# First stage of a graph layer: edge casts on ScalarE, a shorter code formula, product blocks emptied one by one, maxima ahead of the code transposes

## The edit

In the first stage the casts of the edge lists go from VectorE to ScalarE. The code is formed with fewer steps: the shift by 7 and the multiplication by the window's width become one shift by 6 and a mask, the fifteen subtractions of the window's first destination become one with a broadcast operand, and the clamped distance goes into the code with one multiply-add less. The low part of the source gets room of its own, apart from that of the clamped distance. The four blocks of Wv Wo are scaled and reduced one by one, between other steps, instead of four and then one reduction; the product with the root's diagonal runs ahead of them. The maxima over the partitions come before the code transposes, which now go two by two with one ScalarE copy for both. Tiles 0 and 1 of x are loaded and their moments taken in the first stage. The high part of Wv Wo goes from VectorE to ScalarE, and the two parts of M go in slices into the second stage's loop.

```diff
...
         t_code = regionZ[0:PW, 3072:3072 + NE].rearrange("p (r e) -> p r e", r=NT)
         t_far = regionZ[0:PW, 3072 + NE:3072 + 2 * NE].rearrange("p (r e) -> p r e", r=NT)
-        t_low = t_far
+        t_low = regionA[0:PW, 0:NE].rearrange("p (r e) -> p r e", r=NT)
         tables = regionZ[0:PW, 3072 + 2 * NE:3072 + 4 * NE].bitcast(I32).rearrange("p (r v e) -> p r v e", r=NT, v=2)
         t_src, t_dst = tables[:, :, 0, :], tables[:, :, 1, :]
...
         XR = 4
-        xin = [z32(at, D) for at in (3072, 3072 + D, 3072 + 4 * NE, 3072 + 4 * NE + D)]
+        xin = [z32(at, D) for at in (3072 + 4 * NE, 3072 + 4 * NE + D, 3072, 3072 + D)]
         norm_x = [sem(f"norm_x_loaded{b}") for b in range(XR)]
         oneblock = z32(5632, P)
 
...
+        def moments(dve, t):
+            b = t % 2
+            dve.wait_ge(norm_x[t % XR], t // XR * 16 + 16)
+            dve.bn_stats(stats[:, b], xin[t % XR]).then_inc(norm_moments, 1)
+            dve.wait_ge(norm_moments, t * 2 + 1)
+            dve.bn_aggr(xaggr[:, t], stats[:, b]).then_inc(norm_moments, 1)
+            dve.wait_ge(norm_moments, t * 2 + 2)
+            dve.tensor_scalar(veps[:, b:b + 1], xaggr[:, t, 1:2], EPS, None, ALU.add).then_inc(norm_var, 1)
+
+        def root_of_variance(pool, t):
+            pool.wait_ge(norm_var, t + 1)
+            pool.tensor_tensor(xrstd[:, t:t + 1], veps[:, t % 2:t % 2 + 1], half[:, 0:1], ALU.pow).then_inc(norm_rstd, 1)
 
         counted = {}
 
@@ -292,18 +318,26 @@
                 with nc.allow_non_contiguous_dma(reason="four vectors of 512 words down the partitions"):
                     for r, name in enumerate(("bq", "bk", "bv", "var")):
                         sp.dma_start(bcols[:, r], w[name].rearrange("(k p) -> p k", p=P)).then_inc(cols_loaded, 16)
-                for i, name in ((WQ, "Wq"), (WK, "Wk"), (WV, "Wv"), (WO, "Wo"), (W1, "W1"), (W2, "W2"), (WF, "Wf")):
+                def weight(i, name):
                     sp.dma_start(wraw[:, i], w[name].rearrange("(k p) n -> p k n", p=P)).then_inc(wsem[i], 16)
+
+                for i, name in ((WQ, "Wq"), (WK, "Wk"), (WV, "Wv")):
+                    weight(i, name)
                 for r, name in ((BO, "bo"), (MEAN, "mean"), (SCALE, "scale"), (BIAS, "bias")):
                     sp.dma_start(mixrows[:, r], w[name].rearrange("(a n) -> a n", a=1).to_broadcast([P, D])
                                  ).then_inc(mixrows_loaded, 16)
+                for i, name in ((WO, "Wo"), (W1, "W1"), (W2, "W2"), (WF, "Wf")):
+                    weight(i, name)
+                sp.wait_ge(prep_found, 2)
+                for b in range(2):
+                    sp.dma_start(xin[b], x_t[b]).then_inc(norm_x[b], 16)
                 for r, name in ((B1, "b1"), (G1, "g1"), (BE1, "be1"), (B2, "b2"), (G2, "g2"), (BE2, "be2")):
                     sp.dma_start(rows[:, r], w[name].rearrange("(a n) -> a n", a=1).to_broadcast([P, D])
                                  ).then_inc(rows_loaded, 16)
 
 
                 sp.wait_ge(prep_turned, NJ)
-                for b in range(XR):
+                for b in range(2, XR):
                     sp.dma_start(xin[b], x_t[b]).then_inc(norm_x[b], 16)
 
             @block.gpsimd
@@ -341,6 +375,8 @@
                         in_=edges.rearrange("c v e -> c (v e)"),
                         in_offset=bass.IndirectOffsetOnAxis(ap=chunki[0:PW, g:g + 1], axis=0),
                     ).then_inc(prep_gathered, 16)
+                for t in range(2):
+                    root_of_variance(pool, t)
 
             @block.tensor
             def _(pe):
@@ -362,6 +398,12 @@
                                         start=(i == 0), stop=(i == K - 1))
                     ins.then_inc(weights_made, 1)
 
+                pe.wait_ge(weights_diag, 2)
+                pe.wait_ge(weights_out, K)
+                for k in range(K):
+                    ins = pe.matmul(ps[:, 0, k * P:(k + 1) * P], onesq, vardiag[:, k], start=True, stop=True)
+                ins.then_inc(weights_made, 1)
+
                 pe.wait_ge(wsem[WO], 16)
                 for a in range(K):
                     for i in range(K):
@@ -369,19 +411,7 @@
                                         start=(i == 0), stop=(i == K - 1))
                     ins.then_inc(weights_made, 1)
 
-
                 pe.wait_ge(weights_diag, 1)
-                pe.wait_ge(weights_out, K)
-                for k in range(K):
-                    ins = pe.matmul(ps[:, 0, k * P:(k + 1) * P], onesq, vardiag[:, k], start=True, stop=True)
-                ins.then_inc(weights_made, 1)
-                pe.wait_ge(weights_rep, 1)
-                for i in range(K):
-                    ins = pe.matmul(ps[:, 1, :], rep[BK][:, i], wt[:, WQ, i, :], start=(i == 0), stop=(i == K - 1))
-                ins.then_inc(weights_made, 1)
-                for i in range(K):
-                    ins = pe.matmul(ps[:, 2, :], rep[BV][:, i], wraw[:, WO, i, :], start=(i == 0), stop=(i == K - 1))
-                ins.then_inc(weights_made, 1)
                 for b in range(K):
                     for i in range(K):
                         ins = pe.matmul(ps[:, 3, b:b + 1], wt[:, WK, i, b * P:(b + 1) * P], bcols[:, BQ, i:i + 1],
@@ -390,20 +420,29 @@
                     ins = pe.matmul(ps[:, 3, K:K + 1], rep[BQ][:, i], bcols[:, BK, i:i + 1],
                                     start=(i == 0), stop=(i == K - 1))
                 ins.then_inc(weights_made, 1)
+                for i in range(K):
+                    ins = pe.matmul(ps[:, 1, :], rep[BK][:, i], wt[:, WQ, i, :], start=(i == 0), stop=(i == K - 1))
+                ins.then_inc(weights_made, 1)
+                pe.wait_ge(weights_max, 1)
+                pe.transpose(ps[0:8, 7, 0:P], wide[:], ident[:]).then_inc(weights_all, 1)
+                for i in range(K):
+                    ins = pe.matmul(ps[:, 2, :], rep[BV][:, i], wraw[:, WO, i, :], start=(i == 0), stop=(i == K - 1))
+                ins.then_inc(weights_made, 1)
+                pe.wait_ge(weights_max, 2)
+                pe.matmul(ps[:, 7, P:P + 8], onesq[0:8], maxima[0:8], start=True, stop=True).then_inc(weights_all, 1)
 
                 pe.wait_ge(weights_out, K + 2)
                 pe.wait_ge(prep_coded, 1)
+                pe.wait_ge(prep_cast, 3)
                 for j in range(NJ):
-                    if j >= 2:
-                        pe.wait_ge(prep_kept, j - 1)
+                    pair, half_of = divmod(j, 2)
+                    if pair >= 2:
+                        pe.wait_ge(prep_kept, pair - 1)
                     rows_of = slice(j * P // G, (j + 1) * P // G)
-                    pe.transpose(ps[:, j % 2, 0:PW], t_code[:, rows_of].rearrange("p r e -> p (r e)"), ident[0:PW, 0:PW])
-                    pe.transpose(ps[:, j % 2, P:P + PW], t_low[:, rows_of].rearrange("p r e -> p (r e)"),
+                    at = half_of * 2 * P
+                    pe.transpose(ps[:, pair % 2, at:at + PW], t_code[:, rows_of].rearrange("p r e -> p (r e)"), ident[0:PW, 0:PW])
+                    pe.transpose(ps[:, pair % 2, at + P:at + P + PW], t_low[:, rows_of].rearrange("p r e -> p (r e)"),
                                  ident[0:PW, 0:PW]).then_inc(prep_turned, 1)
-                pe.wait_ge(weights_max, 1)
-                pe.transpose(ps[0:8, 7, 0:P], wide[:], ident[:]).then_inc(weights_all, 1)
-                pe.wait_ge(weights_max, 2)
-                pe.matmul(ps[:, 7, P:P + 8], onesq[0:8], maxima[0:8], start=True, stop=True).then_inc(weights_all, 1)
 
             @block.scalar
             def _(act):
@@ -414,14 +453,27 @@
                 for a in range(K):
                     act.wait_ge(weights_made, a + 1)
                     act.copy(mraw[:, a, :], ps[:, a, :]).then_inc(weights_out, 1)
-                for j in range(NJ):
-                    g, s = divmod(j, SPAN)
-                    act.wait_ge(prep_turned, j + 1)
-                    act.copy(codelow[:, :, s].rearrange("p v (w g) -> p v g w", g=QW)[:, :, g],
-                             ps[:, j % 2, 0:2 * P].rearrange("p (v n) -> p v n", v=2)[:, :, 0:PW]).then_inc(prep_kept, 1)
+                act.wait_ge(prep_gathered, 16 * QW + 16)
+                act.copy(t_dst.bitcast(F32), t_dst).then_inc(prep_cast, 1)
+                act.wait_ge(prep_found, 3)
+                act.copy(t_code, t_code.bitcast(I32)).then_inc(prep_cast, 1)
+                act.wait_ge(prep_found, 4)
+                act.copy(t_low, t_src).then_inc(prep_cast, 1)
+
+                def keep_codes(pair):
+                    n = min(2, NJ - pair * 2)
+                    act.wait_ge(prep_turned, pair * 2 + n)
+                    act.copy(codelow[:, :, 0].rearrange("p v (w g) -> p g v w", g=QW)[:, pair * 2:pair * 2 + n],
+                             ps[:, pair % 2, 0:n * 2 * P].rearrange("p (g v n) -> p g v n", g=n, v=2)[:, :, :, 0:PW]
+                             ).then_inc(prep_kept, 1)
+
+                PAIRS = (NJ + 1) // 2
+                keep_codes(0)
```

(151 more changed lines are left out.)

## What the kernel has to compute

```python
# x: (3750, 512) float32; src, dst: 123750 edges, sorted by dst, the same random edges in both directions plus one loop per node
xn = layernorm(x)
# graph part: two graph convolutions
deg = segment_sum(1, d);  norm = rsqrt(deg[s]) * rsqrt(deg[d])      # self-loops are added once more
h = gelu(layer_norm(segment_sum(norm * (xn @ W1)[s], d) + b1, g1, be1))
h = layer_norm(segment_sum(norm * (h @ W2)[s], d) + b2, g2, be2)
gnn = gelu(h + xn)
# mixing part
q = xn @ Wq + bq;  k = xn @ Wk + bk;  v = xn @ Wv + bv
att = softmax(q @ k.T);  att = att / (1e-9 + att.sum(over rows))
mix = (v * att.sum(over rows)) @ Wo + bo
mix = relu((mix - bn_mean) * rsqrt(bn_var + eps) * bn_scale + bn_bias) + xn
x = x + gnn + mix
# last part: a product in fp8
out = x + fp8_matmul(layernorm(x), Wf)
```

## The kernel as it stood

| what | us |
|---|---|
| median of 3 runs | 1926.95 |
| the profiled execution, its own time | 1926.84 |
| its span in the trace | 1925.1 |
| TensorE busy in the span | 1834.5 (95%) |
| VectorE busy in the span | 1360.2 (71%) |
| ScalarE busy in the span | 807.4 (42%) |
| first stage: VectorE's idle time while the last edges come | 6.05, until 42.16 |
| fifteen rounds of code transposes and copies | 60.37 to 71.31 |
| scales ready on VectorE (last step L536) | 73.88 |
| second stage: first VectorE instruction | 81.65 |
| second stage: last product done, last VectorE instruction | 179.29, 178.02 |
| third stage: first TensorE instruction | 182.98 |

### Profiler output for the unedited kernel

The page is one execution under the profiler, slowest core; times in us unless marked ns, Lnnn a source line. Parts: engine busy times, 40 slices in busy tenths (PEclk is TensorE's granted clock), DMA queues, the critical chain, the costliest instruction groups (busy, mean ns, idle before and its releaser), DMA issues. The chain is left out here.

```text
span 1925.1 us, 35073 instructions
## 1 busy us (share of the span) xinstructions
PE 1834.5 (95%) x11935; PEld 951.0 (49%) x11935; DVE 1360.2 (71%) x3614; ACT 807.4 (42%) x2133; POOL 574.9 (30%) x714
## 2 busy tenths in 40 slices
PE   7699999999999999999999999999999999999945
PEld 4355555555555555554544444444454444444422
DVE  5996899999999999996243333333333888777887
ACT  2334788888888888884111111111110000000046
POOL 4022455555555555560000000000001222222223
PEclk9699999999999999999899999999999999999979
DMA  7153011111111111112012111111112444444329
GB/s 252 45 175 110 27 52 50 43 43 43 42 43 43 43 42 43 43 42 84 0 67 80 61 61 61 61 61 61 61 63 90 150 133 147 139 147 140 131 41 128
DMA packets 57022, 151.46 MB, mean 79 GB/s; under 512 B 15809, under 2 KB 16065, under 8 KB 56882
## 3 DMA queue, kind: packets, MB, share of 16 engines
q1 hardware_dynamic: 35682, 110.41, 16.3%
q10 hardware_dynamic: 16416, 29.89, 4.9%
q0 software_dynamic: 4784, 9.34, 3.2%
HBM read 97.04 MB, written 52.58 MB: 78 GB/s over the span
## 5 line engine op out<-in xcount | busy, mean ns | idle before, releaser
L1037 PE MATMUL ps<-regionA,regionZ 128*128 128x512 f16 (+1 forms) x2880 | 607.9, 361 | 2.5 <-DVE regionZ L1539 1.9
L1385 POOL TENSOR_SCALAR regionB<-col,regionB 128x128 f16<-128x128 f16 x469 | 351.9, 762 | 271.7 <-PE ps L1047 257.0
L1037 PEld LDWEIGHTS ps<-regionA,regionZ 128*128 128x128 f16 x2880 | 257.7, 98 | 252.5 <-issue 1.6
L896 PE MATMUL ps<-regionA,regionZ 128*128 128x512 f16 x1682 | 368.6, 379 | 2.0 <-DVE regionZ L1764 2.0
L896 PE MATMUL ps<-regionB,regionZ 128*128 128x512 f16 x1682 | 367.8, 379 | 0.0
L896 PEld LDWEIGHTS ps<-regionA,regionZ 128*128 128x128 f16 x1682 | 164.4, 98 | 200.3 <-DVE regionZ L1764 2.5
L896 PEld LDWEIGHTS ps<-regionB,regionZ 128*128 128x128 f16 x1682 | 164.6, 98 | 192.4
L1688 DVE SCALAR_TENSOR_TENSOR regionZ<-ps,f_z,rows 128x512 f32<-128x512 f32 x30 | 22.5, 751 | 279.3 <-PE ps L910 264.0
L1518 DVE TENSOR_SCALAR regionB<-col,regionB 128x128 f16<-128x128 f16 x938 | 219.7, 274 | 0.0
L1254 ACT CAST regionB<-ps 128x240 f16<-128x240 f32 x469 | 167.2, 357 | 100.7 <-PE ps L1047 98.0
L1515 DVE TENSOR_TENSOR regionB<-col,regionB 128x240 f16<-128x240 f16 x469 | 195.9, 418 | 0.3 <-issue 0.3
(11 more groups left out here) (261 smaller groups left out, 2055.5 us busy)
## 6 DMA issues: line engine op xcount, KB each, us to landing
regionZ<-counts_dram SPq DMA_DIRECT2D x59, 960.0 KB, 4.7
counts_dram<-regionB SPq DMA_DIRECT2D x30, 928.0 KB, 3.7
regionZ<-in_x ACTq DMA_DIRECT2D x56, 256.0 KB, 2.8
mix_dram<-regionZ SPq DMA_DIRECT2D x30, 256.0 KB, 2.7
regionZ<-mix_dram ACTq DMA_DIRECT2D x30, 256.0 KB, 3.0
out<-regionZ ACTq DMA_DIRECT2D x28, 256.0 KB, 2.1
out<-regionZ POOLq DMA_DIRECT2D x28, 256.0 KB, 5.0
regionA<-in_W SPq DMA_DIRECT2D x3, 1024.0 KB, 14.2
```

The lines of the kernel that those rows point to most:

```text
L896: ins = pe.matmul(ps[:, b, :], cbuf[:, b, i, :], y[:, i, h, :], start=(i == 0 and h == 0), stop=False)
L1037: ins = pe.matmul(ps[:, 2 + g % SB, 0:n], gparts[:, b, l, k, :], xparts[:, r, k, a:a + n], start=(k == 0 and l == 0 and r == 0), stop=(k = ...
L1385: ins = pool.tensor_scalar(lowhot[:, u % RING, q], col16[:, 0:P], column(low, t, u, q), None, ALU.is_equal)
```

## Expected

VectorE was taken to set the first stage's end before, ScalarE after (near 75.5), saving 5.5 to 6 us, plus 0.5 to 1 until the second stage's first product; 1926.95 less 6.5 is 1920.5 us, range 1917.5 to 1923.5.

## On the chip

The edit hardly moved the run time (-0.23%).

The changed kernel takes 1921.95 us (median of 20 runs, 1919.73 to 1923.76), the kernel before 1926.69 us (20 runs, 1922.91 to 1931.01): a ratio of 0.9977, 95% interval 0.9970 to 0.9984. The profiled execution took 1922.43 us, its span 1920.7 us.

The account below looks back on a forecast made before the run.

Parts of the forecast that it names:

- The mechanism: First stage: less VectorE work behind 42.16 (7.8 us removed) and the idle 6.05 us filled, VectorE alone ending 13 us earlier.
- The time of the scales: First stage: with the maxima behind TensorE's bias products, the scales are ready at about 65.6 instead of 73.9.
- The list of removed work: First stage, VectorE behind 42.16: casts 3.5, code step 2.16, subtractions about 0.9, Wv Wo high part 1.29; 7.8 us.
- ScalarE ends the stage: First stage: behind the scales ScalarE has two high parts of 2.00 and seven pair copies, ending near 75.5; saves 5.5 to 6 us.
- the seven copies of code pairs: First stage, ScalarE behind the high parts: seven copies, estimated at 0.8 us each.
- The start of the second stage: Up to the second stage's first product: first moments done, x tile 2 still on its way; 0.5 to 1 us more gained.
- The step on M's slices: Second stage: four low slices of M, about 0.7 us each, fit into VectorE's 4.8 us of slack.
- The way to a slower kernel: TensorE's transposes and ScalarE's pair copies don't overlap (1.6 us a pair), M's slices add 2.8 us: 1929; slower has chance 0.03.

## Review

### Why the prediction was right in the total and wrong in several steps

The change made the kernel 0.2% faster: 1921.95 us after 1926.69, ratio 0.9977 (0.9970 to 0.9984). The forecast was 1920.5 us, from 1917.5 to 1923.5, with 6.5 us saved; 4.7 were.

- **Main cause of the gain: VectorE has less left to do behind TensorE's last products.** In the kernel before it stood idle for 6.05 us until the last edges landed at 42.16, worked through the codes until 58.9, and only then came to the mix rows, the Wv Wo blocks and the maxima; the scales, on which the splitting of weights hangs, were ready at 73.88. Afterwards this work lies in the idle time and between TensorE's products, and the scales are ready at 66.56. With the casts back on VectorE and the idle time open again, nothing else undone, the first stage was as long as before (63.1 us against 62.5; 58.7 with the change) and the kernel took 1923.55 against 1925.06 us, ratio 0.9995 (0.9984 to 1.0006). Of the 7.4 us by which the scales come earlier, counted from the first products, these two parts make 4.3. The other 3.1 belong to the rest (the shorter formula, the order of the maxima, the blocks emptied one by one), whose parts no run separates, and ScalarE's longer way behind the scales takes as much away. The mechanism was forecast. The time of the scales (73.9 to about 65.6) was right but for 1 us; the prediction gives no working for it, so that the closeness is partly luck.
- **The list of removed work was not a sum.** The prediction counted 3.5 us of casts as taken off VectorE's path. In the changed kernel VectorE waits 4.8 us for TensorE, 3.33 of them for the product of the bias bk with Wq, so that the casts would have had room: with them back on VectorE it still waited 2.51 us there, and the ratio to the kernel before was 0.998. The casts and the filled idle time share one reserve: the casts alone cost nothing, and both undone at once cost 4.3 us. By the same count the idle time alone, open again, would cost about 1.3 us (6.1 us of work moved behind 42.12, less the 4.8); that is an estimate from the changed kernel's trace, not a run.
- **The product of the bias with Wq took 5.32 us, not the 3.60 of before.** The prediction says that the maxima come behind the bias products and has no time for them. The change puts forty matmuls with one column each (4.6 us, 48.70 to 53.27) in front of it, and the granted clock, 1.00 until 52, falls to 0.50 (1.2 of 2.4 GHz) from 54 to 56. With those matmuls spread between 512-column ones the clock stayed at 1.00, the bias product took 3.68 us, the scales came 1.6 us earlier counted from the first products, and the first stage was 1.8 us shorter (one execution). That is more than the 1.0 us by which the forecast of the scales was missed. In four of the other executions the clock stayed low for longer, and the one-column matmuls and the bias product together took 11.4 us instead of 9.8. The page TensorE: Matmul & The Clock Gate of the Trainium skill (Part 1: The HAM clock gate) says that the gate is set by how busy the engine has lately been. By the profile's busy time these traces don't follow that: the clock fell behind the one-column matmuls although TensorE's busy time reads 2.00 of 2.00 us in every window there. The measurement decides.
- **ScalarE ends the stage, as forecast, but later: 77.30 instead of 75.5.** The scales are 1.0 us later, and the seven copies of code pairs, put at 0.8 us each without a row for it, took 0.98 (70.45 to 77.30, with the waits between them), 1.25 us more; the rest of the way was 0.4 shorter than counted. So the stage got 3.7 us shorter in the profile and not 5.5 to 6. That ScalarE is the end was shown by moving one high part of 2.00 us back to VectorE: from the first high part to the second stage it then took 9.44 us instead of 11.30. This part of the change costs about 1.9 us where it was counted as 1.3 saved.
- **The start of the second stage: gain larger, and mostly given back.** The first product comes 4.64 us behind the stage's start instead of 6.40, as the first moments are there already: 1.8 us, forecast 0.5 to 1. But it takes 5.00 us instead of 3.91, which gives 1.1 back: both start at a clock of 0.50, but before it was up to 0.90 in the window from 90 to 92, 2 to 4 us behind the product's start, and afterwards it is 0.50 from 84 to 86 and 0.71 from 86 to 88. With TensorE kept busy by dummy transposes ahead of the stage the product took 4.12 us.
- **The step on M's slices was wrong.** The prediction set 65.18 us of VectorE's work against 70.00 of TensorE's and found 4.8 us of slack for 2.8 us of slices. Most of that slack isn't there: VectorE's turn for a tile lasts 2.94 us, with the gaps between its instructions, TensorE's 3.03, which leaves 0.09 us a tile. A slice makes VectorE's turn 0.66 us longer, four tiles win back 0.36, and once the lead of 0.8 us is used up TensorE waits: three tile periods of 3.23, 3.35 and 3.35 us, 0.84 us in all. With the slices behind the loop the stage lasted 100.67 us instead of 101.55.
- **The way to a slower kernel** (transposes and copies of pairs one after the other, 1.6 us a pair) didn't come about: they overlap, at 0.98 us a pair.

What the traces place adds up: 7.3 us earlier at the scales, 3.6 lost behind them, 1.8 won to the first product, 1.1 lost in it, 0.85 lost in the tiles, is 3.5 us at the third stage, against 6.5 in the forecast. The other 0.9 us of the spans and 1.2 of the medians need no cause of their own: the unchanged stages from the third on took between 1737.5 and 1742.1 us in eight profiled executions, and the interval of the ratio reaches from 3.1 to 5.8 us. That the measured time lies inside the range is owed in part to the width of 6 us: 3.5 us less than the 1926.95 of the forecast is 1923.4, just inside.

### What to carry to other kernels

Work that is taken off an engine is worth only what exceeds the waiting that the new order leaves on it: list the engine's waits after the change, and let all removals draw on them together. When the end of a stage moves to another engine, what was handed to that engine in the same change turns from a saving into a cost; here 2.00 us of ScalarE against 1.29 of VectorE. Slack in a loop is to be counted per turn, from the start of one turn to that of the next with the gaps between the instructions, and against the lead at the moment, not as idle time of the stage. Before products with few columns are put in front of ones with many, look at what the clock does behind them.

### What the hardware showed that I had not expected

- TensorE's clock fell in a stretch in which the profile has it 100% busy, behind 40 matmuls with one column each from 48.70 to 53.27: clock 1.00 up to 52, 0.76 from 52 to 54 and 0.50 from 54 to 56. The moment isn't fixed: with the casts back on VectorE the clock was already 0.56 from 50 to 52, and the 512-column product of a bias with Wq behind these matmuls took 5.36 us; with one high part back on VectorE it took 6.67, with dummy transposes added further on 6.37, and 3.60 in the kernel before, where it runs ahead of them.
- ScalarE's copy of 512 elements from the accumulators takes 0.59 us when it writes them one after the other (copies of M in both kernels) and 1.02 when it scatters them over two tables with a stride of fifteen words; with 256 scattered elements it took 0.59. So joining two copies into one saved 0.16 us of 1.18, not half. No run changed only the order of the writes. The page SBUF — State Buffer of the Trainium skill (Door 1: The DMA port swizzle) says that consecutive accesses run at full bandwidth only within a 16-byte line and that a step to another line costs extra; the two rows are in line with that, as the scattered 4-byte words are 60 bytes apart and so in a line of their own each. The timeline of ScalarE in the changed kernel, a copy of M and the first copy of a pair:

```profile
33.27 0.59 ACT L455 COPY regionB<-ps 128x512 f32<-128x512 f32 x1 [2.85 <-PE ps L397]
...
64.95 1.02 ACT L466 COPY regionB<-ps 128x512 f32<-128x512 f32 x1 [15.18 <-PE ps L444]
```

- The first stage starts its products between 17.80 and 19.23 us in eight profiled executions, by the arrival of the weights for the most part: the first transposes, which wait for Wq, start between 9.45 and 10.30. Absolute times of two traces are to be compared from such a common point.
